# Twelve of 64 scans with both inputs in SBUF instead of one in PSUM, in a twelve-layer selective-scan kernel

## The chip, the cores and the metric

The kernel runs on one core of a Trainium2 chip. The metric is device time in microseconds (us) of one launch that does all twelve layers on all eight images. The kernel before took 20549.0 us (median of three runs, 20538.54 to 20569.3).

## What is computed

Eight images of 256 channels and 1024 positions pass through twelve layers. Each layer normalises over channels, projects, and runs two state-space scans over the positions, one forward and one backward, with 16 states per channel. The part that matters here is the scan and its two inputs:

```python
delta = jax.nn.softplus(jnp.einsum('blr,dr->bld', delta, dtp_w) + dtp_b)
dA = jnp.exp(delta[..., None] * A)
dBu = delta[..., None] * Bm[:, :, None, :] * x[..., None]
def step(h, inputs):
    dA_t, dBu_t, C_t = inputs
    h = dA_t * h + dBu_t
    y = jnp.einsum('bdn,bn->bd', h, C_t)
    return (h, y)
...
return x1 * z + x2 * z + skip
```

With u = delta·x, each (channel half, direction, state) needs exp(delta·A), u·B, the recurrence h = dA·h + dBu along the positions, the product h·C, and the sum of these products over states and directions.

## The kernel before

One **item** is one image in one layer; there are 8 × 12 = 96, and `it` counts them. An item has 64 **tiles** k (two channel halves × two directions × 16 states), each 128 partitions × 1024 positions in float32. A tile k passes through five engines:

- ScalarE (ACT) makes exp(delta·A) in `tile_exp` (L567).
- TensorE (PE) spreads the row B over all partitions into a PSUM tensor `bv[k % 2]` (`rep_b`, L747). There are two of these, `bv0` and `bv1`, two PSUM banks each.
- VectorE (DVE) multiplies in place, `bv = u * bv` (`times_b`, L906), and scans (`scan`, L922), with the result in an SBUF ring of 11 buffers `tile`.
- GpSimd (POOL) multiplies the scanned tile by C in place (`product`, L388). C comes by a DMA that spreads one row over 128 partitions into one of four buffers (`load_c` on the SP queue).
- TensorE adds the tile into the PSUM sum `y` (`add_up`, L757), five tiles later (`LAG`).

For most tiles the exponential goes to the tile's own ring buffer, and the scan reads that buffer (SBUF) and `bv` (PSUM) and overwrites the buffer. For the twelve tiles in `SHARED`, all of odd k, u·B is made on GpSimd instead: the row B is spread by a DMA into `v`, one of two SBUF buffers, and `times_b` of GpSimd (L398), six tiles ahead (`V_AHEAD`), multiplies it by u in place. `rep_b` and DVE's `times_b` are left out for these tiles, so `bv[k % 2]` is free in their turn. The kernel before puts their exponential there.

```python
SHARED = (7, 11, 15, 21, 25, 29, 35, 39, 45, 49, 57, 61)
```

Every engine runs its instructions in the order in which they are written, slot by slot; waits are on counting semaphores. `h_ready` counts scans, `summed` counts tiles added into `y`, `da_ready` counts exponentials, `vp_ready` counts the u·B of GpSimd. `gap(k)` is the distance to the tile that had the same ring buffer before (10 or 11). ScalarE runs three tiles ahead of the others (`AHEAD`) and has, between the exponentials, the steps that prepare the next item (`prepare`: activations out of PSUM, softplus pieces, copies), which TensorE's matrix products and GpSimd's products of that item wait for. DVE takes tiles in pairs: the one or two `times_b` of the pair, then its two scans.

Of the kernel before, what the change touches and what calls it, by code (L numbers as in the profile page):

```python
# [6 lines left out]
ACT = mybir.ActivationFunctionType  # L7
# [10 lines left out]
def conv_seq_kernel(nc, x, ln_g, ln_b, proj_w, proj_b, convf_w, convf_b, convb_w, convb_b,  # L18
# [17 lines left out]
    NB_TILE, NC, NV = 11, 4, 2  # L36
# [4 lines left out]
    SHARED = (7, 11, 15, 21, 25, 29, 35, 39, 45, 49, 57, 61)  # L41
# [42 lines left out]
    with ExitStack() as ctx:  # L84
        def sb(name, shape, dt=F32):
            return ctx.enter_context(nc.sbuf_tensor(name, shape, dt))

        def sem(name):
            return ctx.enter_context(nc.semaphore(name))
# [3 lines left out]
        bv = [ctx.enter_context(nc.psum_tensor(f"bv{i}", [P, T], F32)) for i in range(2)]  # L93
# [18 lines left out]
        def delta_of(d, s):  # L112
            return delta1[s] if d else delta0

        def u_of(d, s):
            return u1[s] if d else u0
# [12 lines left out]
        v_sb = [sb(f"v{i}", [P, T]) for i in range(NV)]  # L129
# [75 lines left out]
        h_ready = sem("h_ready")  # L205
        p_ready = sem("p_ready")
        summed = sem("summed")
# [7 lines left out]
        def tiles(it, k):  # L215

            return it * TILES + (SEED + k)

        def own(it, k):

            return it * (TILES - len(SHARED)) + (k - sum(t < k for t in SHARED))

        def others(it, k):
            return it * len(SHARED) + sum(t < k for t in SHARED)
# [7 lines left out]
        def tile_of(k):  # L232
            return tile[PLACE[k]]

        def gap(k):
            return next(g for g in range(1, TILES + 1) if PLACE[(k - g) % TILES] == PLACE[k])
# [7 lines left out]
        def half(h):  # L244
            return slice(h * HALF, (h + 1) * HALF)
# [6 lines left out]
        def early(it, n):  # L252

            return isinstance(it, int) and it < n
# [8 lines left out]
        def run_layers(weights, slots, prepare, begin, tail, load_raw, e, first=FIRST, alone=0):  # L263
            def no_weights(part):
                pass

            def turn(it, b, s, more, next_weights=no_weights):

                slots(it, s, first, TILES, more, next_weights, b)
                if more:  # L270
                    slots(it + 1, 1 - s, 0, first, more - 1, no_weights, b)
                else:
                    tail(it, s, b)

            load_raw(0)

            for k in range(-EARLY, alone):
                prepare(k, 0, 0)
            for part in range(PARTS):
                weights(part, 0, 0)  # L280
            for k in range(alone, TILES):
                prepare(k, 0, 0)
            for k in range(-EARLY, FIRST - first):
                prepare(k, 1, 1)
            begin()
            slots(0, 0, 0, first, 2, no_weights)
            with e.Fori(0, LAYERS - 1) as layer:
                load_raw(layer + 1)
                with e.Fori(0, NB // 2 - 1) as pair:
                    it = layer * NB + pair * 2  # L290
                    turn(it, pair * 2, 0, 2)
                    turn(it + 1, pair * 2 + 1, 1, 2)
                it = layer * NB + (NB - 2)
                turn(it, NB - 2, 0, 2, lambda part: weights(part, layer + 1, it + 2))
                turn(it + 1, NB - 1, 1, 2)
            last = (LAYERS - 1) * NB
            with e.Fori(0, NB // 2 - 1) as pair:
                it = pair * 2 + last
                turn(it, pair * 2, 0, 2)
                turn(it + 1, pair * 2 + 1, 1, 2)  # L300
            turn(last + NB - 2, NB - 2, 0, 1)
            turn(last + NB - 1, NB - 1, 1, 0)
# [188 lines left out]
        def _(act):  # L491
# [62 lines left out]
            def tile_exp(it, k, s):  # L554
                c, d, n = k // HALF_TILES, (k // NS) % DIRS, k % NS
                if k == 0:
                    act.wait_ge(a_ready, it + 1)
                    for j in range(DIRS):
                        act.wait_ge(delta_ready[j], it * 16 + 16)

                if k in SHARED:
                    act.wait_ge(h_ready, tiles(it, k - 1))
                    to = bv[k % 2]
                else:
                    act.wait_ge(summed, tiles(it, k + 1 - gap(k)))
                    to = tile_of(k)
                nc.scalar.activation(to[:], delta_of(d, s)[:, c, :], ACT.Exp,  # L567
                                     scale=a_step[s][:, c, n:n + 1]).then_inc(da_ready, 1)

            def both_signs(e, h, i, j, to, bias, done):  # L570
# [326 lines left out]
        @block.vector  # L897
        def _(dve):
            dve.sem_inc(h_ready, SEED)

            def times_b(it, k, s):
                c, d = k // HALF_TILES, (k // NS) % DIRS
                if k == 0:
                    dve.wait_ge(u_ready, it * 2 + 2)
                dve.wait_ge(b_ready, own(it, k + 1))
                nc.vector.tensor_tensor(bv[k % 2][:], u_of(d, s)[:, c, :], bv[k % 2][:],  # L906
                                        ALU.mult).then_inc(v_ready, 1)

            def scan(it, k):
                d = (k // NS) % DIRS  # L910
                dve.wait_ge(da_ready, tiles(it, k + 1))
                h = tile_of(k)[:]
                if k in SHARED:
                    dve.wait_ge(summed, tiles(it, k + 1 - gap(k)))
                    dve.wait_ge(vp_ready, others(it, k + 1))
                    a, b = bv[k % 2][:], v_sb[SHARED.index(k) % NV][:]
                else:
                    dve.wait_ge(v_ready, own(it, k + 1))
                    a, b = h, bv[k % 2][:]
                if d:  # L920
                    h, a, b = h[:, ::-1], a[:, ::-1], b[:, ::-1]
                nc.vector.tensor_tensor_scan(h, a, b, 0.0, ALU.mult, ALU.add).then_inc(h_ready, 1)  # L922

            def finish(it, s, c):

                dve.wait_ge(gate_ready, it + 1)
                dve.wait_ge(y_back, it * DT + (c + 1))
                to = yt[:] if c else z[s][:, 0, :]
                nc.vector.tensor_tensor(to, banks[:], z[s][:, c, :], ALU.mult).then_inc(gated, 1)  # L929

            def prepare(k, n, s):
                for h in range(NH):
                    if k == CENTRE_AT[h]:
                        dve.wait_ge(mean_ready, n * 2 + (h + 1))
                        if not early(n, 2):
                            dve.wait_ge(skip_summed, (n - 1) * (DIRS * DT))
                        nc.vector.tensor_tensor(w[s][:, :, half(h)], pre[:, :, half(h)],  # L937
                                                bank[h][:].unsqueeze(1).to_broadcast([P, DT, HALF]),
                                                ALU.subtract).then_inc(centred, 1)

            def slots(it, s, k0, k1, more, weights, b=None):
                for k in range(k0, k1, 2):
                    times_b(it, k, s)
                    if k + 1 not in SHARED:
                        times_b(it, k + 1, s)
                    for i in range(2):
                        scan(it, k + i)
                        if k + i == FINISH_AT[0]:
                            finish(it, s, 0)
                        if k + i == FINISH_AT[1] and not early(it, 1):  # L950
                            finish(it - 1, 1 - s, 1)
                    if more:
                        for i in range(2):
                            prepare(k + i, it + 1, 1 - s)
                    if more > 1:
                        for i in range(2):
                            prepare(k + i - TILES, it + 2, s)

            def tail(it, s, b):
                finish(it, s, 1)  # L960

            run_layers(nothing, slots, prepare, nothing, tail, nothing, dve)
# [27 lines left out]
```

## Time and profile before

| | |
|---|---|
| time, median of 3 runs | 20549.0 us (20538.54 to 20569.3) |
| profiled execution: span from first to last instruction | 20542.6 us, 6.4 us under the median; no other time of that execution is given |
| DVE busy | 19680.9 us (96%) |
| POOL busy | 19549.3 us (95%) |
| PE busy | 14080.1 us (69%), granted clock 0.929 |
| ACT busy | 11757.2 us (57%) |
| mean share of the DMA engines | 0.70 between 513 and 20320 us |

The profile is taken on the one core. "Busy" counts time in which at least one instruction of the engine ran, so neighbouring instructions that overlap a little are not counted twice; the mean time of one instruction, times their number, can come out above it. Engines: PE is TensorE, PEld its weight loads, DVE VectorE, ACT ScalarE, POOL GpSimd, SP the queue that issues the loads of B and C.

### The profile page before, as it was taken

Reading aid. Unit: us, or ns where it says so; the run is one execution under the profiler, and the core shown is the slowest. Engines: PE = TensorE matmul, PEld = TensorE weight load, DVE = VectorE, ACT = ScalarE, POOL = GpSimd, SP = SyncE. Lnnn points to the kernel's source line nnn. Section 1 sums busy time; section 2 is a strip of 40 time slices with the busy share of each in tenths; the row PEclk is TensorE's granted clock in tenths of the full one; section 3 lists DMA queues with packets and bytes.
Section 4 is the critical chain, followed back from the end, with each engine's and each line's share of the span. In section 5 each row is a group of like instructions: output and inputs, shape, how many; then the busy total and the mean of one; then the engine's idle time right before and its main releaser. Section 6 shows DMA issues by size and latency. Waiting matters only on the chain.

```text
span 20542.6 us, 252482 instructions
## 1 busy us (share of the span) xinstructions
PE 14080.1 (69%) x74979; PEld 9711.5 (47%) x76320; DVE 19680.9 (96%) x11520; ACT 11757.2 (57%) x12601; POOL 19549.3 (95%) x8658
## 2 busy tenths in 40 slices
PE   6676666666666666666666666666666666666666
PEld 4444444444444444444444444444444444444444
DVE  7999999999999999999999999999999999999999
ACT  5555555655556555555655556555565555556554
POOL 7999999999999999999999999999999999999999
PEclk9999999999999999999999999999999999999998
DMA  6666776767667677676767767677676676667676
GB/s 204 217 219 220 221 219 216 223 219 225 216 217 225 215 221 219 217 222 218 222 216 220 221 216 220 219 221 220 220 225 214 222 219 218 221 218 224 218 222 202
DMA packets 1214199, 4494.45 MB, mean 219 GB/s; under 512 B 161408, under 2 KB 172160, under 8 KB 1163392
## 3 DMA queue, kind: packets, MB, share of 16 engines
q1 hardware_dynamic: 1078912, 3934.73, 55.8%
q0 software_dynamic: 82944, 503.35, 12.6%
q10 hardware_dynamic: 50688, 36.88, 0.7%
q8 instruction: 724, 11.86, 0.2%
q14 instruction: 931, 7.63, 0.1%
HBM read 3945.94 MB, written 134.22 MB: 199 GB/s over the span
## 4 chain that ended last, share of the span: by engine, by line
issue 41%; DVE 31%; PE 18%; ACT 7%; DVEq 1%; ACTq 1%; POOL 1%; DMA 0%; POOLq 0%
DVE tile L922 21%; DVE bv L906 8%; PE bank L784 6%; PE y L757 6%; PE bv L747 4%; ACT tile L567 3%; DVE w L937 1%; ACT bv L567 1%; ACT tmp L575 1%; PE bank L778 1%; ACT delta L572 1%; ACT pre L575 1%; PE bank L837 0%; POOL tile L388 0%; DVE z L929 0%
## 5 line engine op out<-in xcount | busy, mean ns | idle before, releaser
L388 POOL TENSOR_TENSOR tile<-tile,c 128x1024 f32<-128x1024 f32 x6144 | 14694.6, 2520 | 895.5 <-DVE tile L922 549.7
L922 DVE TENSOR_TENSOR_SCAN tile<-tile,bv 128x1024 f32<-128x1024 f32 x4992 | 11203.3, 2274 | 183.2 <-ACT tile L567 47.9
L747 PE MATMUL bv<-parts,select 128*128 128x512 bf16 x8643 | 2956.1, 413 | 6043.1 <-DVE tile L922 5985.1
L757 PE MATMUL y<-ident,tile 128*128 128x128 f32 x49152 | 6994.3, 294 | 52.3 <-issue 50.1
L757 PEld LDWEIGHTS y<-ident,tile 128*128 128x128 f32 x49152 | 6420.6, 154 | 1270.6 <-issue 408.8
L906 DVE TENSOR_TENSOR bv<-u,bv 128x1024 f32<-128x1024 f32 x4992 | 5951.9, 1214 | 537.5 <-PE bv L747 515.9
L567 ACT ACTIVATE tile<-delta,a_step 128x1024 f32<-128x1024 f32 x4992 | 5540.3, 1143 | 846.0 <-PE y L757 522.3
L747 PEld LDWEIGHTS bv<-parts,select 128*128 128x128 bf16 x9984 | 702.9, 101 | 7744.3 <-DVE tile L922 7334.6
L567 ACT ACTIVATE bv<-delta,a_step 128x1024 f32<-128x1024 f32 x1152 | 1287.2, 1117 | 3703.9 <-DVE tile L922 3703.6
L398 POOL TENSOR_TENSOR v<-u,v 128x1024 f32<-128x1024 f32 x1152 | 2853.3, 2477 | 0.0
L922 DVE TENSOR_TENSOR_SCAN tile<-bv,v 128x1024 f32<-128x1024 f32 x1152 | 2608.6, 2264 | 0.0
L784 PE MATMUL bank<-z,wt 128*128 128x512 f32 x3072 | 1516.7, 629 | 200.4 <-ACT z L594 197.6
L571 ACT ACTIVATE tmp<-bank,vec 128x512 f32<-128x512 f32 x768 | 527.0, 686 | 1437.2 <-PE bank L837 950.9
L837 PE MATMUL bank<-dbc,wt_dbc 128*128 128x512 f32 x1536 | 822.1, 629 | 123.3 <-ACT dbc L620 122.2
L784 PEld LDWEIGHTS bank<-z,wt 128*128 128x128 f32 x3072 | 561.6, 198 | 721.2 <-issue 442.8
L571 ACT ACTIVATE pre<-bank,vec 128x512 f32<-128x512 f32 x768 | 531.5, 692 | 628.5 <-PE bank L784 623.3
L784 PE MATMUL bank<-pre,mean_w 128*128 128x512 f32 x1536 | 726.4, 606 | 12.5 <-DMA pre<-in_x_dram 12.1
L784 PE MATMUL bank<-w,wt 128*128 128x512 f32 x1536 | 716.2, 599 | 1.3 <-ACT wt L551 1.3
L587 ACT ACTIVATE pre<-w 128x1024 f32<-128x1024 f32 x192 | 203.1, 1058 | 871.5 <-DVE w L937 871.5
L572 ACT ACTIVATE delta<-bank,vec 128x512 f32<-128x512 f32 x768 | 533.5, 695 | 0.0
L594 ACT ACTIVATE z<-bank,pbias 128x512 f32<-128x512 f32 x384 | 257.8, 671 | 425.4 <-PE bank L784 425.4
L406 POOL TENSOR_TENSOR w<-w,tmp 128x1024 f32<-128x1024 f32 x192 | 472.6, 2462 | 12.9 <-ACT tmp L670 12.9
(71 smaller groups left out, 10382.8 us busy)
## 6 DMA issues: line engine op xcount, KB each, us to landing
c<-c_rows SPq DMA_DIRECT2D x6144, 512.0 KB, 4.8
v<-c_rows SPq DMA_DIRECT2D x1152, 512.0 KB, 5.2
w<-pre POOLq DMA_DIRECT2D x96, 1024.0 KB, 12.1
xf<-tmp POOLq DMA_DIRECT2D x96, 1024.0 KB, 11.0
delta<-pre POOLq DMA_DIRECT2D x96, 1024.0 KB, 8.0
delta<-tmp POOLq DMA_DIRECT2D x96, 1024.0 KB, 10.1
pre<-out_dram SPq DMA_DIRECT2D x88, 1024.0 KB, 7.2
out_dram<-z POOLq DMA_DIRECT2D x96, 512.0 KB, 10.3
```

Source lines behind the costliest of these rows:

```text
L388: nc.gpsimd.tensor_tensor(tile_of(k)[:], tile_of(k)[:], c_sb[k % NC][:], ALU.mult).then_inc(p_ready, 1)
L398: nc.gpsimd.tensor_tensor(v, u_of(d, s)[:, c, :], v, ALU.mult).then_inc(vp_ready, 1)
L406: nc.gpsimd.tensor_tensor(wh, wh, tmp[:, 0:1, half(h)].to_broadcast([P, DT, HALF]), ALU.mult).then_inc(normed, 1)
L567: nc.scalar.activation(to[:], delta_of(d, s)[:, c, :], ACT.Exp, scale=a_step[s][:, c, n:n + 1]).then_inc(da_ready, 1)
L571: nc.scalar.activation(scratch[j][:, e, half(h)], bank[i % 2][:], ACT.Abs, bias=bias).then_inc(abs_done, 1)
L572: nc.scalar.activation(to[:, e, half(h)], bank[i % 2][:], ACT.Relu, bias=bias).then_inc(done, 1)
L747: mm = pe.matmul(bv[k % 2][:, half(h)], select[:, n:n + 1].to_broadcast([P, P]), parts_of(d, s)[:, half(h)], start=True, stop=True)
L757: mm = pe.matmul(y[:, chunk(q)], tile_of(k)[:, chunk(q)], ident[:], is_transpose=True, start=(k % HALF_TILES == 0 and q % (CHUNKS // NH) = ...
L784: mm = pe.matmul(dst[:], lhs(c), rhs[:, c, half(h)], start=(c == 0), stop=(c == DT - 1))
L837: pe.matmul(bank[i % 2][:], wt_dbc[:, DT + e, :], dbc[:, half(h)], start=True, stop=True).then_inc(dtp_ready, 1)
L906: nc.vector.tensor_tensor(bv[k % 2][:], u_of(d, s)[:, c, :], bv[k % 2][:], ALU.mult).then_inc(v_ready, 1)
L922: nc.vector.tensor_tensor_scan(h, a, b, 0.0, ALU.mult, ALU.add).then_inc(h_ready, 1)
```

## The change

For the twelve tiles in `SHARED`, `tile_exp` no longer waits for the scan two tiles earlier and no longer writes `bv`; it waits until the ring buffer is free (`summed`) and writes there, as for every other tile. The scan of such a tile reads its ring buffer and `v`, both in SBUF, and overwrites the ring buffer. Its own wait for `summed` is left out.

```diff
@@ tile_exp, ScalarE @@
-                if k in SHARED:
-                    act.wait_ge(h_ready, tiles(it, k - 1))
-                    to = bv[k % 2]
-                else:
-                    act.wait_ge(summed, tiles(it, k + 1 - gap(k)))
-                    to = tile_of(k)
-                nc.scalar.activation(to[:], delta_of(d, s)[:, c, :], ACT.Exp,
+                act.wait_ge(summed, tiles(it, k + 1 - gap(k)))
+                nc.scalar.activation(tile_of(k)[:], delta_of(d, s)[:, c, :], ACT.Exp,
                                      scale=a_step[s][:, c, n:n + 1]).then_inc(da_ready, 1)
@@ scan, VectorE @@
                 h = tile_of(k)[:]
+                a = h
                 if k in SHARED:
-                    dve.wait_ge(summed, tiles(it, k + 1 - gap(k)))
                     dve.wait_ge(vp_ready, others(it, k + 1))
-                    a, b = bv[k % 2][:], v_sb[SHARED.index(k) % NV][:]
+                    b = v_sb[SHARED.index(k) % NV][:]
                 else:
                     dve.wait_ge(v_ready, own(it, k + 1))
-                    a, b = h, bv[k % 2][:]
+                    b = bv[k % 2][:]
```

No instruction moves to another place in its engine's order; operands and waits change. On VectorE, at tiles 10 and 11 of an item inside the loop over pairs of images, the kernel before has (SCALAR_TENSOR_TENSOR is the scan; REGISTER_ALU rows set up or hold a wait):

```order
L905 REGISTER_ALU
L906 TENSOR_TENSOR bv0<-u1_0,bv0 128x1024 [waits b_ready]
L911 REGISTER_ALU
L922 SCALAR_TENSOR_TENSOR tile0<-tile0,bv0 128x1024 [waits v_ready,da_ready]
L911 REGISTER_ALU
L915 REGISTER_ALU [waits summed,da_ready]
L922 SCALAR_TENSOR_TENSOR tile1<-bv1,v1 128x1024 [waits vp_ready]
```

and the changed kernel, at the same place:

```order
L900 REGISTER_ALU
L901 TENSOR_TENSOR bv0<-u1_0,bv0 128x1024 [waits b_ready]
L906 REGISTER_ALU
L917 SCALAR_TENSOR_TENSOR tile0<-tile0,bv0 128x1024 [waits v_ready,da_ready]
L906 REGISTER_ALU
L910 REGISTER_ALU [waits da_ready]
L917 SCALAR_TENSOR_TENSOR tile1<-tile1,v1 128x1024 [waits vp_ready]
```

The scan of tile 11 has `tile1` in place of `bv1` as its first input, and the wait for `summed` is gone; all else stands (line numbers are five lower).

On ScalarE, at tiles 7 to 11 of the first item, the kernel before has:

```order
L567 ACTIVATE bv1<-delta0,a_step0 128x1024 [waits h_ready]
L567 ACTIVATE tile8<-delta0,a_step0 128x1024 [waits summed]
L567 ACTIVATE tile9<-delta0,a_step0 128x1024 [waits summed]
L567 ACTIVATE tile0<-delta0,a_step0 128x1024 [waits summed]
L567 ACTIVATE bv1<-delta0,a_step0 128x1024 [waits h_ready]
```

and the changed kernel:

```order
L562 ACTIVATE tile7<-delta0,a_step0 128x1024 [waits summed]
L562 ACTIVATE tile8<-delta0,a_step0 128x1024 [waits summed]
L562 ACTIVATE tile9<-delta0,a_step0 128x1024 [waits summed]
L562 ACTIVATE tile0<-delta0,a_step0 128x1024 [waits summed]
L562 ACTIVATE tile1<-delta0,a_step0 128x1024 [waits summed]
```

The wait for a scan (`h_ready`) at tiles 7 and 11 has become a wait for a free ring buffer.

## Rows read from the trace of the kernel before

**Rows 1.** The page: span, then busy time of each engine (share of the span).

```profile
span 20542.6 us, 252482 instructions
...
PE 14080.1 (69%) x74979; PEld 9711.5 (47%) x76320; DVE 19680.9 (96%) x11520; ACT 11757.2 (57%) x12601; POOL 19549.3 (95%) x8658
```

**Rows 2.** Busy time of each engine by windows: start, steady middle, end of the span.

```profile
core 0: us, PE busy (x) PEld busy (x) DVE busy (x) ACT busy (x) POOL busy (x), PEclk, DMA share, GB/s
0.00:513.00 513.00, 333.98 (x1566) 208.15 (x1592) 392.04 (x230) 296.08 (x330) 402.40 (x195) 0.91 0.66 204
513.00:20320.00 19807.00, 13622.50 (x72684) 9403.35 (x73988) 19087.04 (x11175) 11394.51 (x12210) 18959.06 (x8381) 0.93 0.70 220
20320.00:20543.00 223.00, 123.58 (x731) 99.95 (x740) 201.79 (x117) 66.60 (x62) 187.80 (x84) 0.84 0.58 189
```

**Rows 3.** Groups by line and shape: out<-in, busy us, mean ns | idle before.

```profile
L388 POOL TENSOR_TENSOR tile<-tile,c 128x1024 f32<-128x1024 f32 x6144 | 14694.6, 2520 | 895.5 <-DVE tile L922 549.7 <-DMA c<-c_rows 325.4 <-ACT tmp L579 11.3
L922 DVE TENSOR_TENSOR_SCAN tile<-tile,bv 128x1024 f32<-128x1024 f32 x4992 | 11203.3, 2274 | 183.2 <-ACT tile L567 47.9 <-ACT bv L567 17.4 <-DVE bv L906 3.3
...
L906 DVE TENSOR_TENSOR bv<-u,bv 128x1024 f32<-128x1024 f32 x4992 | 5951.9, 1214 | 537.5 <-PE bv L747 515.9 <-POOL u L433 13.4 <-issue 0.5
L567 ACT ACTIVATE tile<-delta,a_step 128x1024 f32<-128x1024 f32 x4992 | 5540.3, 1143 | 846.0 <-PE y L757 522.3 <-DMA delta<-tmp 190.1 <-issue 132.4
...
L398 POOL TENSOR_TENSOR v<-u,v 128x1024 f32<-128x1024 f32 x1152 | 2853.3, 2477 | 0.0
L922 DVE TENSOR_TENSOR_SCAN tile<-bv,v 128x1024 f32<-128x1024 f32 x1152 | 2608.6, 2264 | 0.0
...
L567 ACT ACTIVATE bv<-delta,a_step 128x1024 f32<-128x1024 f32 x1152 | 1287.2, 1117 | 3703.9 <-DVE tile L922 3703.6
...
L937 DVE TENSOR_TENSOR w<-pre,bank 128x1024 f32<-128x1024 f32 x192 | 229.5, 1195 | 96.2 <-PE bank L784 96.2
...
L929 DVE TENSOR_TENSOR yt<-bank,z 128x1024 f32<-128x1024 f32 x96 | 116.9, 1217 | 37.6 <-PE bank L778 37.2
L929 DVE TENSOR_TENSOR z<-bank,z 128x1024 f32<-128x1024 f32 x96 | 115.1, 1199 | 0.0
```

**Rows 4.** Waits: engine, line <- awaited: us in total, times, longest.

```profile
ACT bv L567 <- DVE tile L922: 3703.6, 942, 14.0
...
POOL tile L388 <- DVE tile L922: 549.7, 539, 3.4
ACT tile L567 <- PE y L757: 522.3, 247, 13.6
DVE bv L906 <- PE bv L747: 515.9, 729, 4.1
...
POOL tile L388 <- DMA c<-c_rows: 325.4, 223, 3.1
...
PE bank L784 <- ACT z L594: 197.6, 96, 2.6
...
PE bank L837 <- ACT dbc L620: 122.2, 73, 4.9
```

**Rows 5.** Lines L922 and L388 by form: ns min/median/max, first and last start.

```profile
L922 DVE TENSOR_TENSOR_SCAN tile<-bv,v x1152: 2264/2264/2267, 136.8 to 20519.2; 128x1024 f32<-128x1024 f32 x192
...
L388 POOL TENSOR_TENSOR tile<-tile,c x6144: 2332/2507/3004, 117.0 to 20528.3; 128x1024 f32<-128x1024 f32 x199
```

**Rows 6.** Timeline 10158 to 10176 us, DVE and POOL: start, us, instruction.

```profile
10161.56 2.29 DVE L922 TENSOR_TENSOR_SCAN tile<-tile,bv 128x1024 f32<-128x1024 f32 x1
10163.77 2.26 DVE L922 TENSOR_TENSOR_SCAN tile<-bv,v 128x1024 f32<-128x1024 f32 x1
...
10158.34 14.38 POOL L388 TENSOR_TENSOR tile<-tile,c 128x1024 f32<-128x1024 f32 x6
10172.28 2.76 POOL L398 TENSOR_TENSOR v<-u,v 128x1024 f32<-128x1024 f32 x1
```

## The prediction

> **What bounds the kernel now.** I read the busy totals first. DVE is busy 19680.9 of 20542.6 us and POOL 19549.3 [rows 1]: two engines that are nearly full, with only 131.6 us between them; PE and ACT have room. The windows say that this is no average over unlike stages: in the 19807 us of the steady middle DVE is busy for 19087.04 and POOL for 18959.06, so DVE has 720 us of idle time there and POOL 848; POOL's other 146 us of idle time lie at the start (513.00 less 402.40) and the end (223.00 less 187.80) [rows 2]. So the kernel ends when both of them are through, and whatever is added to either in the steady middle shows in the time almost at once. The waits tell what little idle time there is: DVE waits 515.9 us for the B rows that PE spreads, POOL 549.7 us for scans and 325.4 us for the loads of C [rows 4]. The longest wait of ACT, 3703.6 us for scans before the exponentials of the shared tiles [rows 4], costs next to nothing: the scans of DVE waited only 47.9 + 17.4 = 65.3 us for exponentials of either kind [rows 3].
>
> Then the operands. There are six groups of DVE instructions, and in each exactly one input is in PSUM (`bv` or `bank`) and one in SBUF [rows 3]. POOL's large products, on the other hand, read two SBUF inputs. The reader is to see that no row of this trace shows DVE with two SBUF inputs, which is what 12 × 96 = 1152 scans are given.
>
> **The change, part by part.**
>
> *The exponentials.* 1152 activations write SBUF instead of PSUM: 1143 ns in place of 1117 [rows 3], 1152 × 26 ns = 30 us more on ACT. They are hidden: ACT is busy 57% of the span [rows 1]. If that cover were gone, the price would be these 30 us.
>
> *ACT's wait.* The wait for the scan two tiles back, 3703.6 us, goes. Behind it in ACT's queue stand the later exponentials and the preparation of the next item, so these come earlier. In its place comes the wait for a free ring buffer, which cost the other 4992 exponentials 522.3 us [rows 4]; for 1152 that makes about 120 us of ACT, hidden as well. DVE itself had waited for that buffer, but now the exponential follows the wait, so the extreme price is 1152 × 1.14 = 1313 us, if each exponential stood on the path. I take 11 us or nothing (47.9 us × 1152/4992), because DVE's waits for the same form of exponential were that small [rows 3]. The gain from an earlier ACT has a bound: the 65.3 us above, and the 197.6 + 122.2 us that PE waited for ACT before products [rows 4], since behind those in PE's queue stand the B rows for which DVE waits. Together 385 us at most, 0 at least. It counts only while DVE and POOL get no slower, so I take 0 in the sum.
>
> *The scans.* 1152 scans change their first input from PSUM to SBUF. By their own nearest row they would stay at 2264 ns [rows 5], price 0. That row, however, has a PSUM input, and the nearest rows with two SBUF inputs are POOL's: a product of the same size takes 2332 ns at least, where DVE's with one input in PSUM takes 1214 on average [rows 3, 5]. While POOL streams two SBUF operands nearly all the time, a second SBUF stream of DVE has to come by a way that nothing here shows to be free. The upper end is that a scan and a POOL product exclude each other. Then POOL stands still for 1152 × 2264 ns = 2608 us, and DVE waits for the product in flight. POOL runs back to back around these scans, six products in 14.38 us, 2.40 each, with a shared scan in the midst of them [rows 6], so DVE's wait is half a product on average, 1.20 us: 1152 × 1.20 = 1382 us.
>
> The trace decides between the ends only by form. I take the upper end, because the rows nearest in their operands, two SBUF inputs, are those that need twice the time of DVE's rows, and because DVE's rows are so even (2264 to 2267 ns over 1152 scans with POOL busy beside them [rows 5]) that they tell only of the kind that never meets POOL. The Trainium skill, "SBUF — State Buffer", section "Who interferes with whom", says that a Vector instruction with at most one SBUF input, outside the faster two-port modes, does not contend with GpSimd; the even 2264 ns agree. It says also that one with two SBUF inputs contends with a GpSimd instruction that reads SBUF, and in its summary that the second of them to issue blocks until the first is through; no row here shows that. By that rule the sum is the one below; by the scan's own nearest row it would be 20543 us.
>
> **The sum**, against the profiled execution. POOL: 19549.3 busy + 2608 blocked = 22157 us. DVE: 19680.9 + 1382 = 21063 us. POOL becomes the bound by 1094 us. Its waits for scans, 549.7 us, then go, since DVE gets ahead within the ring; its other idle time, 993.3 - 549.7 = 443.6 us, stays (C loads, start, end). 22157 + 444 = **22601 us**, 2058 more than the span of 20542.6; on the median, which lies 6.4 us higher, **22607 us** (+10%). If all idle time but the 146 us of start and end went, it would be 22303; if all stayed, 23151.
>
> **What is late next.** POOL's products come later, so PE adds tiles up later and ring buffers come free later. ACT then waits for `summed` in place of scans, and DVE for exponentials, whenever DVE has used up its lead of some five tiles (ring of ten or eleven less `LAG`). DVE's idle time should grow in that form. The loads of C wait for products, not products for them, so 325.4 us should rather fall.
>
> **The rivals.**
>
> 1. *By turns.* The two streams share the way element by element, and nobody is shut out. POOL reads 2048 elements per partition in 2.40 us, the scan adds 1024; if POOL is at the limit of that way, 3072 take 3.60 us, 1.20 more. POOL: 19549 + 1152 × 1.20 + 444 = 21375 us; DVE's scans would grow by about as much, to 21063 of work, so it comes out near **21380** (+4%). For it: POOL's own two operands share something already, if they are why a product takes 2332 ns. Against: no row shows any slowing of one engine by the other in part.
> 2. *The queue favours POOL.* Exclusion, but DVE gets its turn only when POOL runs out of ready products. Then POOL begins again with nothing in store after each shared scan, and waits for one more scan, up to 2264 ns: between 22601 and 22601 + 2608 = 25209, about **23900** in the middle. For it: POOL does six products without a gap [rows 6]. Against: 539 waits of POOL for scans [rows 4], nearly six an item, show that its store is mostly empty.
> 3. *No interference.* DVE reads two SBUF inputs as well as one. The place that changes is ACT's queue, freed of 3703.6 us of waits; then half of the 385 us above is a fair share, 190 us: **20350** (-1%). It decides if a shared scan costs less than 190/1152 = 0.17 us more than now, on either engine. For it: ACT's queue holds preparation that PE waits for. Against: ACT is not what DVE waits for, 65.3 us in all.
> 4. *Nothing moves.* As 3, and the earlier ACT buys nothing, because DVE and POOL have 720 and 848 us of idle time in the middle and little of it is ACT's: **20550**. That the change does not do what it says is no rival: the order shows `tile1<-tile1,v1` where `tile1<-bv1,v1` stood.
>
> **How the numbers follow.** Exclusion with a fair turn 0.58 (22303 to 23151), rival 2 0.08, rival 1 0.19 (20700 to 21900), rival 3 0.07, rival 4 0.08. The number is that of the likeliest case, 22607. A range for 8 in 10 takes in the fair exclusion, the lower half of rival 2 and nearly all of rival 1: 20950 to 23800; what it leaves out are rivals 3 and 4 (0.15) and the edges. A measurement of this kernel can tell 0.2%, some 41 us, from no change. Faster 0.07 is rival 3; same 0.08 is rival 4; slower 0.85 the rest.
>
> **What would show it.** If I am right: the group of shared scans (`tile<-tile,v`) has a mean well above 2264 ns and is spread instead of even, or DVE shows gaps before it; POOL's products beside it are lengthened by up to 2264 ns, so that the mean of L388 rises from 2520 ns to about 2520 + 2608/6144 = 2940; ACT's wait for scans is gone and its wait for PE `y` has grown. By turns, both groups would be longer by some 1.2 us and neither would stop. If the shared scans still stand at 2264 ns and POOL's products at 2520, the step on the scans is wrong, and the time is that of rival 3 or 4. If the scans are lengthened but POOL's products are not, then DVE alone pays, and the sum fails at POOL: DVE's 21063 plus its 862 us of idle time bound it at 21925.

## The result, and the profile after

The changed kernel takes 23362.08 us (median of four runs, 23351.42 to 23382.18), beside 20559.15 us for the kernel before on the same chip: a ratio of 1.1367 (95% interval 1.1351 to 1.1383). The forecast was 22607 us, slower; the direction and the exclusion held, but DVE's wait was more than twice the one forecast, and DVE and not POOL is the bound.

The page of the changed kernel begins with the span and the busy totals, which answer to [rows 1]:

```profile
span 23380.1 us, 253400 instructions
...
PE 15071.0 (64%) x76320; PEld 10176.2 (44%) x76320; DVE 22721.1 (97%) x11520; ACT 11817.5 (51%) x12601; POOL 21220.3 (91%) x8658
```

The span grew by 2837.5 us. On DVE that is 3040.2 us more busy time and 202.7 less idle; on POOL 1671.0 more busy and 1166.5 more idle. DVE is now the bound, and POOL waits for it. The groups by line and shape, of DVE and then of POOL, which answer to [rows 3], say where the busy time went:

```profile
L917 DVE TENSOR_TENSOR_SCAN tile<-tile,bv 128x1024 f32<-128x1024 f32 x4992 | 11198.4, 2273 | 134.8 <-ACT tile L562 15.9
L901 DVE TENSOR_TENSOR bv<-u,bv 128x1024 f32<-128x1024 f32 x4992 | 5940.6, 1212 | 413.2 <-PE bv L742 396.0 <-POOL u L433 12.4 <-issue 0.4
L917 DVE TENSOR_TENSOR_SCAN tile<-tile,v 128x1024 f32<-128x1024 f32 x1152 | 5659.8, 4913 | 0.0
...
L388 POOL TENSOR_TENSOR tile<-tile,c 128x1024 f32<-128x1024 f32 x6144 | 15725.8, 2611 | 2036.0 <-DVE tile L917 1843.4 <-DMA c<-c_rows 168.3 <-ACT tmp L574 11.8
L398 POOL TENSOR_TENSOR v<-u,v 128x1024 f32<-128x1024 f32 x1152 | 3059.5, 2656 | 0.0
```

The five DVE groups with an input in PSUM are nearly as they were (the two largest 2273 against 2274 ns and 1212 against 1214). The 1152 scans with two inputs in SBUF took 5659.8 us instead of 2608.6: all of DVE's 3040 us are theirs. Line L917 by form, and L388, with min/median/max in ns (answering to [rows 5]), show that this is no even price:

```profile
L917 DVE TENSOR_TENSOR_SCAN tile<-tile,bv x4992: 2250/2276/2290, 115.3 to 23362.5; 128x1024 f32<-128x1024 f32 x200
L917 DVE TENSOR_TENSOR_SCAN tile<-tile,v x1152: 2264/3636/17707, 137.6 to 23355.4; 128x1024 f32<-128x1024 f32 x192
...
L388 POOL TENSOR_TENSOR tile<-tile,c x6144: 2327/2366/4457, 117.8 to 23365.0; 128x1024 f32<-128x1024 f32 x199
```

The fastest such scan is as fast as before, the median waits 1.37 us, the slowest 15.4; a product of POOL takes up to 2.1 us longer than its median, nearly a whole scan. The timeline of the changed kernel, first DVE and then POOL (start, us, instruction), has a cheap and a dear case within 25 us:

```profile
10017.30 2.29 DVE L917 TENSOR_TENSOR_SCAN tile<-tile,bv 128x1024 f32<-128x1024 f32 x1
10019.50 13.66 DVE L917 TENSOR_TENSOR_SCAN tile<-tile,v 128x1024 f32<-128x1024 f32 x1
...
10043.33 3.47 DVE L917 TENSOR_TENSOR_SCAN tile<-tile,v 128x1024 f32<-128x1024 f32 x1
...
10018.82 2.12 POOL L420 TENSOR_TENSOR parts<-dbc,parts 32x1024 bf16<-32x1024 f32 x1
10020.91 2.35 POOL L388 TENSOR_TENSOR tile<-tile,c 128x1024 f32<-128x1024 f32 x1
10023.21 0.84 POOL L425 DMA_DIRECT2D delta<-tmp  x1
10023.83 2.60 POOL L388 TENSOR_TENSOR tile<-tile,c 128x1024 f32<-128x1024 f32 x1
10026.13 2.59 POOL L398 TENSOR_TENSOR v<-u,v 128x1024 f32<-128x1024 f32 x1
10028.42 2.59 POOL L388 TENSOR_TENSOR tile<-tile,c 128x1024 f32<-128x1024 f32 x1
10033.25 2.36 POOL L388 TENSOR_TENSOR tile<-tile,c 128x1024 f32<-128x1024 f32 x1 [2.24 <-DVE tile L917]
...
10040.12 4.53 POOL L433 TENSOR_TENSOR u<-delta,xf 128x2048 f32<-128x2048 f32 x1
10044.61 4.34 POOL L388 TENSOR_TENSOR tile<-tile,c 128x1024 f32<-128x1024 f32 x1
```

The profile counts the wait as part of the scan, so take 2.26 us off its end to see when it began to work. The scan at 10043.33 ended at 10046.80, so it began at 10044.54, when POOL's product of u ended; the next product started at 10044.61 and took 4.34 us instead of 2.36. Here the turn was fair: the scan waited for the product in flight, and the next product waited for the scan. The scan at 10019.50 ended at 10033.16 and began at 10030.90, when POOL's last ready product ended (10028.42 + 2.59 = 31.01): five POOL instructions had started while it waited, and then POOL stood idle for 2.24 us until the scan was done.

The waits, which answer to [rows 4]:

```profile
ACT tile L562 <- PE y L752: 3538.9, 1033, 15.8
POOL tile L388 <- DVE tile L917: 1843.4, 1129, 4.3
...
DVE bv L901 <- PE bv L742: 396.0, 437, 2.7
POOL tile L388 <- DMA c<-c_rows: 168.3, 130, 3.0
...
DVE tile L917 <- ACT tile L562: 15.9, 10, 2.7
```

ACT's long wait has only changed its object, from scans (3703.6 us) to free ring buffers. POOL's wait for scans more than tripled; the forecast had it gone. The mean granted clock of TensorE, between its two levels of 1.2 and 2.4 GHz, fell from 0.929 to 0.868, with PE busy 64% of the span instead of 69%; but DVE waited less for PE's B rows than before (396.0 us against 515.9), so the time did not go there.

**Which scans are dear.** The 692 shared scans that start between 1000 and 15000 us are sorted here by POOL's run at their start (its instructions since its last idle time; full-width means 128 partitions):

| POOL at the start of the scan | scans | wait under 0.3 us | 0.3 to 2.5 us | over 2.5 us |
|---|---|---|---|---|
| idle | 94 | 91 | 2 | 1 |
| in a run of full-width products only | 321 | 38 | 281 | 2 |
| in a run with a 96- or 32-partition product or a DMA issue | 277 | 59 | 8 | 210 |

Over the whole span, the 151 scans that start with POOL idle wait 0.00 us on average, the 542 in a run of full-width products 1.20 us, and the other 459 wait 5.24 us, which is 2403 of the 3051 us.

The same can be counted end by end. A waiting scan got in at the end of a POOL instruction if it began to work within 0.4 us of that end. In a run of full-width products with another product next, it got in at 534 of 537 ends. In a run with a narrower product or a DMA issue and another product next, it got in at 8 of 741. Where POOL went idle next, it got in at all 275. Where a DMA issue came next in such a run, it got in at 163 of 247, so some of the dear scans do not wait to the end of the run.

So theory and rivals for the experiments. **Theory:** a scan with two SBUF inputs and a GpSimd product exclude each other; the scan's turn comes at the end of a product after full-width products, but only at the end of POOL's run after a narrower one or a DMA issue. **Rivals:** ACT's new wait is the cost; each such scan costs the same, 2.44 us of time, whatever POOL does.

### The profile page after: what moved, and what is told of

The parts are those of the page before. It is cut to its first block, busy times and chain, and to the rows that moved or that the text cites. A ratio compares the mean times of both kernels' runs of the same rounds, so it can differ in the third digit from the quotient of the medians.

```text
span 23380.1 us, 253400 instructions
## 1 busy us (share of the span) xinstructions
PE 15071.0 (64%) x76320; PEld 10176.2 (44%) x76320; DVE 22721.1 (97%) x11520; ACT 11817.5 (51%) x12601; POOL 21220.3 (91%) x8658
## 4 chain that ended last, share of the span: by engine, by line
issue 46%; DVE 28%; PE 13%; ACT 6%; POOL 3%; DMA 2%; DVEq 1%; ACTq 1%; POOLq 0%; SPq 0%
DVE tile L917 19%; DVE bv L901 8%; PE bank L779 5%; PE y L752 4%; ACT tile L562 3%; PE bv L742 3%; POOL tile L388 2%; DMA c<-c_rows 2%; DVE w L932 1%; ACT pre L570 1%; ACT tmp L570 1%; POOL dbc L415 1%; PE bank L773 0%; PE bank L832 0%; DVEq L900 0%
## 5 line engine op out<-in xcount | busy, mean ns | idle before, releaser
L388 POOL TENSOR_TENSOR tile<-tile,c 128x1024 f32<-128x1024 f32 x6144 | 15725.8, 2611 | 2036.0 <-DVE tile L917 1843.4
L917 DVE TENSOR_TENSOR_SCAN tile<-tile,bv 128x1024 f32<-128x1024 f32 x4992 | 11198.4, 2273 | 134.8 <-ACT tile L562 15.9
L562 ACT ACTIVATE tile<-delta,a_step 128x1024 f32<-128x1024 f32 x6144 | 6809.9, 1145 | 3729.3 <-PE y L752 3538.9
L742 PE MATMUL bv<-parts,select 128*128 128x512 bf16 x9984 | 3410.7, 427 | 8064.2 <-DVE tile L917 8046.3
L752 PE MATMUL y<-ident,tile 128*128 128x128 f32 x49152 | 7388.7, 304 | 70.5 <-issue 68.7
L752 PEld LDWEIGHTS y<-ident,tile 128*128 128x128 f32 x49152 | 6751.2, 160 | 1363.0 <-issue 570.6
L901 DVE TENSOR_TENSOR bv<-u,bv 128x1024 f32<-128x1024 f32 x4992 | 5940.6, 1212 | 413.2 <-PE bv L742 396.0
L917 DVE TENSOR_TENSOR_SCAN tile<-tile,v 128x1024 f32<-128x1024 f32 x1152 | 5659.8, 4913 | 0.0
L398 POOL TENSOR_TENSOR v<-u,v 128x1024 f32<-128x1024 f32 x1152 | 3059.5, 2656 | 0.0
L779 PE MATMUL bank<-w,wt 128*128 128x512 f32 x1536 | 821.7, 673 | 1.3 <-ACT wt L551 1.3
L406 POOL TENSOR_TENSOR w<-w,tmp 128x1024 f32<-128x1024 f32 x192 | 643.0, 3349 | 13.6 <-ACT tmp L665 13.6
L673 ACT COPY yt<-y 128x1024 f32<-128x1024 f32 x192 | 194.3, 1012 | 737.4 <-PE y L752 737.4
```

Source lines behind the costliest of these rows:

```text
L388: nc.gpsimd.tensor_tensor(tile_of(k)[:], tile_of(k)[:], c_sb[k % NC][:], ALU.mult).then_inc(p_ready, 1)
L398: nc.gpsimd.tensor_tensor(v, u_of(d, s)[:, c, :], v, ALU.mult).then_inc(vp_ready, 1)
L406: nc.gpsimd.tensor_tensor(wh, wh, tmp[:, 0:1, half(h)].to_broadcast([P, DT, HALF]), ALU.mult).then_inc(normed, 1)
L562: nc.scalar.activation(tile_of(k)[:], delta_of(d, s)[:, c, :], ACT.Exp, scale=a_step[s][:, c, n:n + 1]).then_inc(da_ready, 1)
L742: mm = pe.matmul(bv[k % 2][:, half(h)], select[:, n:n + 1].to_broadcast([P, P]), parts_of(d, s)[:, half(h)], start=True, stop=True)
L752: mm = pe.matmul(y[:, chunk(q)], tile_of(k)[:, chunk(q)], ident[:], is_transpose=True, start=(k % HALF_TILES == 0 and q % (CHUNKS // NH) = ...
```

## The experiments

**Only ACT's part.**

```diff
-                    b = v_sb[SHARED.index(k) % NV][:]
+                    b = bv[k % 2][:]
```

> The changed kernel, but the second input of the shared scans is the PSUM tensor bv in place of v, so that each has one input in SBUF and one in PSUM (the scan then takes an old u*B instead of its own: the numbers of these tiles are not the reference's; GpSimd still makes v). The exponentials stay in the ring. Theory (a scan with two SBUF inputs and a GpSimd product exclude each other): the scans are back at 2264 ns, products of GpSimd at about 2500, and the time is 20350 to 20560 us. Rival (the new wait of ScalarE for a free ring buffer, 3538.9 us, is what costs): the time stays near 23360.

It took 20391.1 us, ratio 0.9916 (0.9900 to 0.9933). Line L917 of this run, min/median/max:

```profile
L917 DVE TENSOR_TENSOR_SCAN tile<-tile,bv x6144: 2257/2276/2290, 113.5 to 20363.9; 128x1024 f32<-128x1024 f32 x199
```

All 6144 scans are even again. The ring's new use costs nothing; it gains 0.84%, and DVE's wait for the B rows fell from 515.9 to 333.4 us. The first rival is out: the whole loss, and some 170 us more, lies in the second SBUF input.

**Only the operand's part.** In the changed kernel ACT waits for the scan two tiles back as well:

```diff
+                if k in SHARED:
+                    act.wait_ge(h_ready, tiles(it, k - 1))
                 act.wait_ge(summed, tiles(it, k + 1 - gap(k)))
```

> The changed kernel, where ScalarE waits for the scan two tiles back as before, and for the free ring buffer as well. Only the place of the exponential is changed against the kernel before. Theory (ports alone): within 1% of 23362 us. Rival (ScalarE's earlier or later work is part of it): more than 1% off.

23540.47 us, ratio 1.1448 (1.1428 to 1.1467): 178 us over the changed kernel. Within the 1%, and ACT's freedom is worth about the same 170 to 180 us on either side.

**Eight tiles, and the other four.** `BANKED` tiles keep the old form:

```diff
-                if k in SHARED:
+                if k in BANKED:
                     act.wait_ge(h_ready, tiles(it, k - 1))
...
-                    a, b = bv[k % 2][:], v_sb[SHARED.index(k) % NV][:]
+                    a, b = bv[k % 2][:] if k in BANKED else h, v_sb[SHARED.index(k) % NV][:]
```

> Before, with the change made for eight of the twelve shared tiles; tiles 15, 35, 45 and 57 keep their exponential in PSUM. In the trace of the changed kernel these four took 6.44, 6.51, 6.33 and 12.95 us on average, 23.2 us an item over 2.264 each, of 32.0 for all twelve. Theory (what a scan waits for is a run of GpSimd after a product on fewer partitions or a DMA issue): the eight cost 8.8 us an item or 845 us of VectorE, time about 21400 us (21100 to 21700). Rival (each such scan costs the same, 2813/1152 = 2.44 us): 20549 + 8*96*2.44 = 22420 us.

> Before, with the change made for tiles 15, 35, 45 and 57 alone, the other eight keep their exponential in PSUM. Theory: 23.2 us an item, 20549 + 96*23.2 = 22780 us (22300 to 22900). Rival (same cost for each): 20549 + 4*96*2.44 = 21490 us.

The eight took 22731.21 us (ratio 1.1052, 1.1034 to 1.1071), the four 22132.88 (1.0763, 1.0745 to 1.0781). Both expectations of the theory missed (21400 and 22780), and the rival's as well (22420 and 21490). The mean duration of a shared scan, in us, by tile, over 40 to 58 of the 96 items, says why:

| tile | 7 | 11 | 15 | 21 | 25 | 29 | 35 | 39 | 45 | 49 | 57 | 61 |
|---|---|---|---|---|---|---|---|---|---|---|---|---|
| changed kernel | 3.67 | 3.43 | 6.44 | 3.70 | 3.46 | 2.59 | 6.51 | 2.74 | 6.33 | 2.34 | 12.95 | 5.00 |
| eight in the ring | 3.67 | 3.08 | 2.26 | 6.67 | 3.46 | 2.65 | 2.26 | 3.19 | 2.26 | 4.07 | 2.26 | 16.67 |
| four in the ring | 2.26 | 2.26 | 3.21 | 2.26 | 2.26 | 2.26 | 3.65 | 2.26 | 5.20 | 2.26 | 13.53 | 2.26 |

With tile 57 in PSUM, tile 61 meets the same run of POOL and waits in its place. In the run with eight, DVE's rows and then POOL's:

```profile
6199.18 2.27 DVE L924 TENSOR_TENSOR_SCAN tile<-bv,v 128x1024 f32<-128x1024 f32 x1
...
6211.98 14.96 DVE L924 TENSOR_TENSOR_SCAN tile<-tile,v 128x1024 f32<-128x1024 f32 x1
...
6203.25 0.87 POOL L426 DMA_DIRECT2D delta<-tmp  x1
6203.87 2.65 POOL L389 TENSOR_TENSOR tile<-tile,c 128x1024 f32<-128x1024 f32 x1
...
6227.02 2.36 POOL L389 TENSOR_TENSOR tile<-tile,c 128x1024 f32<-128x1024 f32 x1 [2.24 <-DVE tile L924]
```

Tile 57's scan passes untouched at 6199.18; the next in the new form starts behind a DMA issue and waits until POOL's run is over. The price hangs on the run, not on the tile, so it can't be taken from a profile tile by tile. The mistake was mine: the theory itself says so.

**Breaking the runs.** GpSimd waits for its own narrow products, and for a small memset behind each of its DMA issues, before the next product by C:

```diff
+            def fall_in(name, count):
+                col = list(in_step).index(name)
+                nc.gpsimd.memset(mark2[:, col:col + 1], 0.0).then_inc(in_step[name], 1)
+                pending.append((in_step[name], count))
...
+                for of, count in pending:
+                    pool.wait_ge(of, count)
+                pending.clear()
                 pool.wait_ge(h_ready, tiles(it, k + 1))
...
+                        pending.append((rest_ready, n * 2 + (j + 1)))
...
+                        pending.append((parts_ready, n * 2 + (j + 1)))
```

> The changed kernel, where GpSimd waits, before its next product by C, until its own last product on fewer partitions (L415, L420) and a 128x1 memset behind each of its DMA issues are done: ten such waits an item. Theory (after these, GpSimd's instructions overlap and the scan finds no gap until the run ends): scans get their turn at the next end of a product, none above 5 us or so, mean 3.4 to 3.8 in place of 4.91; VectorE about 21200 us busy, time 22000 to 22700. Rival (length of a run has nothing to do with it): scans up to 17 us as before, time 23360 or more.

> The kernel before with the ten waits an item of GpSimd for itself. What the waits cost by themselves: at up to 0.3 us each 290 us, so 20550 to 20850 us.

22584.93 us (ratio 1.0982, 1.0963 to 1.1000), 777 us under the changed kernel, although the same waits cost the kernel before 0.24% (20611.45 us, ratio 1.0024, 1.0014 to 1.0033). The page and the scans of the run:

```profile
PE 14918.6 (66%) x74979; PEld 10250.5 (45%) x76320; DVE 21489.8 (95%) x11520; ACT 11783.1 (52%) x12601; POOL 21628.7 (96%) x9234
```

```profile
L934 DVE TENSOR_TENSOR_SCAN tile<-tile,v x1152: 2264/3153/11689, 136.5 to 22562.1; 128x1024 f32<-128x1024 f32 x192
```

The mean fell from 4913 to 3838 ns, and POOL, not DVE, is the fuller engine. But the longest scan is 11.7 us, where 5 was expected: tile 7 now takes 9.62 on average. There POOL has run some 16 full-width instructions without a pause, and the scan misses three ends of a product:

```profile
5993.10 11.64 DVE L934 TENSOR_TENSOR_SCAN tile<-tile,v 128x1024 f32<-128x1024 f32 x1
...
5995.61 2.38 POOL L410 TENSOR_TENSOR v<-u,v 128x1024 f32<-128x1024 f32 x1
5997.93 2.36 POOL L418 TENSOR_TENSOR w<-w,tmp 128x1024 f32<-128x1024 f32 x1
6000.23 2.35 POOL L400 TENSOR_TENSOR tile<-tile,c 128x1024 f32<-128x1024 f32 x1
6004.81 2.36 POOL L400 TENSOR_TENSOR tile<-tile,c 128x1024 f32<-128x1024 f32 x1 [2.23 <-DVE tile L934]
```

A narrow product or a DMA issue is thus not the only thing that closes the door. In this run, with another full-width product next, the scan got in at 811 of 815 ends up to the sixteenth full-width instruction of a run. Behind that it got in at 32 of 328, and all 296 misses are at tile 7; at other tiles it got in at 23 of 23. So the length of the run alone does not decide it either.

**Breaking every step.** On top of that, each product by C and each u·B waits until POOL's instruction before it is done:

```diff
                 pending.clear()
+                pool.wait_ge(p_ready, tiles(it, k))
                 pool.wait_ge(h_ready, tiles(it, k + 1))
...
+                pool.wait_ge(p_ready, tiles(it, k + 1 - V_AHEAD))
                 pool.wait_ge(vb_loaded[i % NV], it * (16 * len(SHARED) // NV) + 16 * (i // NV + 1))
```

> As the run with waits of GpSimd for itself, but each product by C and by u waits until GpSimd's instruction before it is done, about 85 waits an item in place of ten. Theory (a scan gets its turn at the end of a product when the next one has not started): no scan above 7 us (one double-size product of 4.6 and the scan), mean 3.3 to 3.7; the 20 us stretch at tile 7 (9.62 us on average there) goes. The waits cost GpSimd about 0.2 us each, so the time is 22500 to 23200 all the same. Rival: scans at tile 7 stay near 10 us.

The scans, and two waits of POOL for itself:

```profile
L939 DVE TENSOR_TENSOR_SCAN tile<-tile,v x1152: 2265/2479/4460, 136.6 to 23606.9; 128x1024 f32<-128x1024 f32 x192
```

```profile
POOL tile L401 <- POOL tile L401: 927.3, 3956, 0.6
...
POOL tile L401 <- POOL v L412: 184.5, 804, 0.5
```

No scan waits more than 2.2 us, tile 7 takes 2.74 us, and the mean is 2855 ns, under the range that I gave. The gap of 0.22 us that the wait makes between two products is enough for the scan to get in. It costs more than it gives: 23633.32 us (ratio 1.1504, 1.1486 to 1.1521), beyond the expected range. POOL is the fuller engine here (busy 21854.3 us, DVE 20441.3), and its waits for itself, the 1112 us above among them, come on top.

**Writing without reading.** GpSimd's product by C becomes a memset of the tile:

```diff
-                nc.gpsimd.tensor_tensor(tile_of(k)[:], tile_of(k)[:], c_sb[k % NC][:],
-                                        ALU.mult).then_inc(p_ready, 1)
+                pool.wait_ge(p_ready, tiles(it, k + 1 - NC))
+                one = slice(k % NC, k % NC + 1)
+                nc.gpsimd.tensor_tensor(mark2[:, one], c_sb[k % NC][:, 0:1], c_sb[k % NC][:, 0:1], ALU.mult)
+                nc.gpsimd.memset(tile_of(k)[:], 0.5).then_inc(p_ready, 1)
```

> The changed kernel, with GpSimd's product by C replaced by a memset of the same tile, which reads nothing, behind a 128x1 product that carries the waits (the sums are then not the reference's). Theory (it is GpSimd's reading that excludes the scan): a scan is long only where GpSimd reads, beside u*B, the norm product and the next item's parts; most of the 1152 stand at 2264 ns and the median falls from 3636 to 2264. Rival (any GpSimd instruction on SBUF excludes it): the median stays above 2264 by about half a memset.

One run, 20511.99 us. The scans, and POOL's groups:

```profile
L920 DVE TENSOR_TENSOR_SCAN tile<-tile,v x1152: 2264/2266/3889, 135.8 to 20487.2; 128x1024 f32<-128x1024 f32 x192
```

```profile
L392 POOL MEMSET tile<- 128x1024 f32 x6144 | 6034.9, 992 | 0.1
L401 POOL TENSOR_TENSOR v<-u,v 128x1024 f32<-128x1024 f32 x1152 | 2769.1, 2404 | 0.0
L391 POOL TENSOR_TENSOR mark<-c 128x1 f32<-128x1 f32 x6144 | 2681.1, 436 | 6446.6 <-DVE tile L920 4506.9 <-issue 973.8 <-DMA c<-c_rows 886.0
```

The median fell to 2266 ns as expected. Of 565 scans between 2000 and 12000 us in the timeline, 107 start inside a reading product and take 2.65 us on average, up to 3.77; 457 start inside none, or as one ends, and take at most 2.32. So two SBUF inputs cost a scan nothing in themselves. The question that the run was meant for stays open: only one of these scans started inside a memset, and no memset ran inside a scan, because the 128x1 product ahead of it reads and was itself held up (436 ns on average). The Trainium skill, "SBUF — State Buffer", section "Who interferes with whom", says that a Vector instruction with two SBUF inputs contends with a GpSimd instruction that reads SBUF and not with one that only writes it: the rows agree with the first half, and no run here shows the second. In its section "Terms" it also says that the shared ports are held for one whole instruction; the trace of the changed kernel shows a scan of 13.66 us that waited while five POOL instructions started, so a wait can outlast one instruction, and here the measurement decides.

**Keeping ACT's gain.** The 0.84% might be had with the scans as before, if ACT made the shared exponentials later in its order and so did not stand in front of the others:

```diff
-                    tile_exp(it, k, s)
+                    if k not in SHARED:
+                        tile_exp(it, k, s)
+                    if k - LATE in SHARED:
+                        tile_exp(it, k - LATE, s)
```

> The kernel before (shared exponentials in PSUM), but ScalarE makes the exponential of a shared tile two tiles later in its order, behind the next two tiles' own, counted by a semaphore of its own; so its wait for the scan two tiles back no longer holds back the exponentials behind it. Theory (the run with one SBUF input was 0.84% faster because ScalarE was free of that wait): 20390 to 20480 us, ratio 0.992 to 0.996. Rival (the gain there came from something else in the ring's use): within 0.2% of before, or slower because VectorE now waits for the late exponentials.

> The same with one tile later in place of two. Theory: part of the gain, 20430 to 20530 us. Rival: as before within 0.2%.

Both lost, as the rival in the first expectation had it: two tiles later 22397.04 us (ratio 1.0901, 1.0886 to 1.0915), one tile later 20848.32 (1.0144, 1.0128 to 1.0159). Waits of the first:

```profile
DVE tile L928 <- ACT bv L568: 1989.6, 757, 14.8
ACT tile L568 <- PE y L762: 1898.3, 783, 7.7
```

By ACT's order, the exponential that now stands in front waits for a ring buffer, and the late one that DVE needs next stands behind it. No version here beats the kernel before with its computation whole.

## Why the prediction was right or wrong, point by point

- *Two SBUF inputs and a GpSimd product exclude each other:* held, shown by the run with one SBUF input (2276 ns median, 20391 us), by the scans of the memset run that meet no reading product (at most 2.32 us), and by POOL's products of up to 4457 ns beside the scans. What the scan waits for was wider than "the product in flight".
- *"DVE's wait is half a product on average, 1.20 us":* this step failed. It measured 4913 - 2264 = 2649 ns, 3051 us in all instead of 1382. What I priced is the fair turn, and where the turn is fair the price is right: 1.20 us on average over the 542 scans in a run of full-width products. The 459 scans that met a run with a narrow product or a DMA issue waited 5.24 us, past the first product and mostly to the end of the run, which is the mechanism of rival 2 for these scans. With runs broken at those places the wait is 1574 ns, with every step broken 591.
- *POOL stands still for 2608 us and becomes the bound:* wrong for the same reason. POOL's busy time rose by 1671 us, less than 2608. Part of the difference is that POOL was idle for some 580 of the 2608 us in which these scans worked, and that its median product was shorter than before (2366 against 2507 ns). POOL waited 1843 us for scans instead of none, and DVE became the bound. The mean of L388 is 2611 ns, not 2940. With the runs broken the forecast order of the two engines does appear (POOL 96%, DVE 95%).
- *The sum:* 22601 against a span of 23380.1, a rise of 2058 against 2837.5. The term that was mis-sized most is DVE's wait. DVE was to be busy for 21063 us and POOL for 22157; measured were 22721 and 21220, so the two errors run in opposite ways and the sum is nearer than its terms. That 23362.08 us lies in the range of 20950 to 23800 is luck in part: it is above the 23151 at which the fair exclusion ends, in the stretch that the range took from rival 2, whose chance was put at 0.08.
- *ACT's wait goes and its gain counts nothing in the sum:* the wait for scans did go, but the rest missed. The new wait is 3538.9 us, far over the 120 us added that I took. And the gain does not vanish when DVE gets slower: it is some 170 us in the run with one SBUF input, close to the 190 of rival 3, and 178 us in the changed kernel.
- *DVE will wait for exponentials once its lead is used up:* did not happen, 15.9 us against 65.3 before: with DVE as the bound, the exponentials are there in time. The C loads' wait fell, from 325.4 to 168.3 us, as said.

## What to carry to other kernels

Before giving a VectorE instruction a second SBUF input, look at what GpSimd reads at that time: the trace of a kernel in which each VectorE instruction has one input in PSUM says nothing about the price. Half of the other engine's instruction is the price of an exclusion only where the turns are fair: ask what stands in its queue and whether it ever leaves a gap, and allow for a wait to the end of a run. And when the price hangs on a run, taking away the dearest instances moves it to the next one.

## What the runs showed of the hardware that I had not expected

A scan that waits can be passed over by GpSimd instructions that start back to back. In the changed kernel it got in at 534 of 537 ends in runs of full-width products, and at 8 of 741 in runs with a narrow product or a DMA issue. With a gap of 0.22 us it always did, within 2.2 us.

The overlap of neighbouring instructions in the trace does not decide it. After a DMA issue each next product starts some 0.30 us before the last ends (10026.13 against 10023.83 + 2.60), and the scan got in at 2 of 518 such ends. But in runs with a narrow product and no DMA issue the overlap is 0.03 to 0.10 us (10020.91 against 10018.82 + 2.12), as between full-width products (10044.61 against 10040.12 + 4.53), and there too the scan was passed over at 217 of 223 ends. At tile 7 of the run with ten waits an item it was passed over at overlaps of 0.03 to 0.11 us. What decides stays open.

The Trainium skill, "GPSIMD Engine Reference", section "Instruction dispatch", says that each GpSimd core starts its share of the next instruction as soon as its share of the last is done, without waiting for the others. The trace gives one start and one end for all cores of an instruction, so no run here shows whether that is what keeps the scan out.
